# Expert gates of six units fetched from a DRAM copy instead of a matmul, with a reordered attention and expert stage

## The diff under test

The transposed gates are copied to SBUF once (`copy_gates`), and the rounded part and the rest are taken from that copy. SyncE sends each chunk's copy (8 rows of 384 values) to a DRAM scratch, waits, and reads it back with each row broadcast to 64 partitions, in two DMAs for each pair of units, for units 2 to 7; `weigh` reads those from SBUF. Units 0 and 1 keep the matmul. The rounded part of the second chunk is gone. The order on DVE and PE changes with it, `hidden(7)` is done in two halves, a warm-up matmul ahead of the convolution is gone, and in attention the transposed mask is added into `ps_p`/`ps_d` ahead of the scores.

```diff
--- before.py
+++ after.py
@@ -44,6 +44,8 @@
 QUADS = EXPERTS // 4
 HALF = EXPERTS // 2
 UNITS = CHUNKS * QUADS
+BROADCAST = ((2, 4), (4, 6), (6, 8))
+SENT = (0, 1)
 UPS = [(0, 0), (0, 1), (0, 2), (0, 3), (0, 4), (0, 5), (0, 6), (1, 0), (0, 7),
        (1, 1), (1, 2), (1, 3), (1, 4), (1, 5), (1, 6), (1, 7)]
 
@@ -135,6 +137,9 @@
         disp = sb("disp", [TOK, TILES, EXPERTS])
         dT = sb("dT", [LOW_ROW + HALF, CHUNKS, 2 * CTOK], F32R)
         both = sb("both", [LOW_ROW + HALF, QUADS, 2, C], F32R)
+        gT = sb("gT", [HALF, CHUNKS, 2 * CTOK])
+        gates = sb("gates", [128, UNITS, 2 * CTOK])
+        gates_dram = nc.dram_tensor("gates_dram", (CHUNKS, HALF, 2 * CTOK), F32, kind="Internal").ap()
         xd = sb("xd", [128, UNITS, 2 * CTOK])
 
         w12 = sb("w12", [128, 2, EXPERTS, HIDDEN])
@@ -219,6 +224,9 @@
         idx_done, wtop_done = sem("idx_done"), sem("wtop_done")
         disp_ready, dT_psum, dT_high, dT_ready = sem("disp_ready"), sem("dT_psum"), sem("dT_high"), sem("dT_ready")
         both_ready, D_psum, xd_ready = sem("both_ready"), sem("D_psum"), sem("xd_ready")
+        gates_copied = sem("gates_copied")
+        s_sent = [sem(f"s_sent{c}") for c in SENT]
+        s_gates = [sem(f"s_gates{n}") for n in range(len(BROADCAST))]
         gates_up, silu_done = sem("gates_up"), sem("silu_done")
         values_up, hid_ready = sem("values_up"), sem("hid_ready")
         down_done, ysum_ready = sem("down_done"), sem("ysum_ready")
@@ -251,6 +259,17 @@
                 sp.dma_start(w12[:, i, :, :], ffn_in[0, :, c0:c0 + EXPERTS * HIDDEN].rearrange(
                     "k (e h) -> k e h", e=EXPERTS)).then_inc(s_w[i], 16)
             sp.dma_start(w3[:], ffn_in[0, :, 2 * EXPERTS * HIDDEN:FFN_COLS]).then_inc(s_w3, 16)
+            for c in SENT:
+                sp.wait_ge(gates_copied, SENT.index(c) + 1)
+                sp.dma_start(gates_dram[c], gT[:, c, :]).then_inc(s_sent[SENT.index(c)], 16)
+                sp.wait_ge(s_sent[SENT.index(c)], 16)
+                for n, (k0, k1) in enumerate(BROADCAST):
+                    if k0 // QUADS == c:
+                        for h in range(2):
+                            r = h * QUADS + k0 % QUADS
+                            row = gates_dram[c, r:r + k1 - k0].rearrange("(a j) n -> a (j n)", a=1)
+                            sp.dma_start(gates[h * C:(h + 1) * C, k0:k1, :].rearrange("p k n -> p (k n)"),
+                                         row.to_broadcast([C, (k1 - k0) * 2 * CTOK])).then_inc(s_gates[n], 16)
             for c in range(CHUNKS):
                 t = slice(c * CHUNK, (c + 1) * CHUNK)
                 sp.wait_ge(res_ready, c + 1)
@@ -359,7 +378,7 @@
 
             def softmax(c):
                 act.wait_ge(shifted, c + 1)
-                nc.scalar.activation(PT[:, c * CHUNK:(c + 1) * CHUNK, :], ps_b[c][0:TOK, 0:CTOK].rearrange(
+                nc.scalar.activation(PT[:, c * CHUNK:(c + 1) * CHUNK, :], ps_o[c][0:TOK, 0:CTOK].rearrange(
                     "p (t m) -> p t m", t=CHUNK), ACT.Exp).then_inc(exp_done, 1)
 
             def sums_of(c):
@@ -404,10 +423,14 @@
                 act.wait_ge(tanh_done, c + 1)
                 nc.scalar.activation(wtop[:, t], tnh[:, t], ACT.Copy, bias=0.5, scale=0.5).then_inc(wtop_done, 1)
 
+            def copy_gates(c):
+                act.wait_ge(dT_psum, c + 1)
+                nc.scalar.copy(gT[:, c, :], ps_o[c][0:HALF, 0:2 * CTOK]).then_inc(gates_copied, 1)
+
             def high_part(c):
-                act.wait_ge(dT_psum, c + 1)
+                act.wait_ge(gates_copied, c + 1)
                 act.wait_ge(both_ready, 3)
-                nc.scalar.copy(dT[0:HALF, c, :], ps_o[c][0:HALF, 0:2 * CTOK]).then_inc(dT_high, 1)
+                nc.scalar.copy(dT[0:HALF, c, :], gT[:, c, :]).then_inc(dT_high, 1)
 
             def copy_ysum(c):
                 act.wait_ge(down_done, c + 1)
@@ -440,13 +463,14 @@
             copy_uT(1)
             silu(1)
             silu(2)
+            copy_gates(0)
             high_part(0)
             tanh(1)
             silu(3)
             silu(4)
             silu(5)
             silu(6)
-            high_part(1)
+            copy_gates(1)
             silu(7)
             copy_ysum(0)
             copy_ysum(1)
@@ -642,23 +666,36 @@
 
             def low_part(c):
                 dve.wait_ge(dT_high, c + 1)
-                nc.vector.tensor_tensor(dT[LOW_ROW:LOW_ROW + HALF, c, :], ps_o[c][0:HALF, 0:2 * CTOK],
+                nc.vector.tensor_tensor(dT[LOW_ROW:LOW_ROW + HALF, c, :], gT[:, c, :],
                                         dT[0:HALF, c, :].bitcast(F32), ALU.subtract).then_inc(dT_ready, 1)
 
             def weigh(k):
-                dve.wait_ge(D_psum, k + 1)
+                sent = [n for n, (k0, k1) in enumerate(BROADCAST) if k0 <= k < k1]
+                if sent:
+                    dve.wait_ge(s_gates[sent[0]], 32)
+                    spread = gates[:, k, :]
+                else:
+                    dve.wait_ge(D_psum, k + 1)
+                    spread = ps_p[:, 0:2 * CTOK]
                 two = xT[:, chunk_cols(k // QUADS)].rearrange("p (a n) -> p a n", a=1).to_broadcast([128, 2, CTOK])
                 nc.vector.tensor_tensor(xd[:, k, :].rearrange("p (q n) -> p q n", q=2),
-                                        ps_p[:, 0:2 * CTOK].rearrange("p (q n) -> p q n", q=2), two, ALU.mult
+                                        spread.rearrange("p (q n) -> p q n", q=2), two, ALU.mult
                                         ).then_inc(xd_ready, 1)
 
             def hidden(k):
                 dve.wait_ge(values_up, k + 1)
                 dve.wait_ge(silu_done, k + 1)
                 c, j = divmod(k, QUADS)
+                values = ps_up[slot_of(1, k)]
+                if k == UNITS - 1:
+                    for q in range(2):
+                        cols = slice(q * CTOK, (q + 1) * CTOK)
+                        nc.vector.tensor_tensor(hid[:, 2 * j + q, :, chunk_cols(c)], values[:, :, cols],
+                                                sil[:, k, :, cols], ALU.mult).then_inc(hid_ready, 1)
+                    return
                 nc.vector.tensor_tensor(
                     hid[:, 2 * j:2 * j + 2, :, chunk_cols(c)].rearrange("p q h n -> p h q n"),
-                    ps_up[slot_of(1, k)][:, :, 0:2 * CTOK].rearrange("p h (q n) -> p h q n", q=2),
+                    values[:, :, 0:2 * CTOK].rearrange("p h (q n) -> p h q n", q=2),
                     sil[:, k, :, :].rearrange("p h (q n) -> p h q n", q=2), ALU.mult).then_inc(hid_ready, 1)
 
             def add_residual(c):
@@ -678,8 +715,8 @@
             pack_low(3)
             copy_maps()
             stats_in(0)
+            scale_in(0)
             centre_h0(0)
-            scale_in(0)
             copy_yT(0)
             copy_Z(0)
             stats_in(1)
@@ -704,22 +741,21 @@
             scale_x(1)
             best_two(1)
             low_part(0)
+            weigh(0)
             places(1)
-            weigh(0)
             dispatch(1)
             weigh(1)
             hidden(0)
             weigh(2)
-            low_part(1)
             weigh(3)
             hidden(1)
+            hidden(2)
+            hidden(3)
             weigh(4)
-            hidden(2)
             weigh(5)
-            hidden(3)
             weigh(6)
+            weigh(7)
             hidden(4)
-            weigh(7)
             hidden(5)
             hidden(6)
             hidden(7)
@@ -814,23 +850,24 @@
                               start=False, stop=(t == CHUNK - 1), skip_group_check=True)
                 last.then_inc(score_done, 1)
 
+            def transposed_mask(c):
+                pe.wait_ge(mask_ready, 1)
+                two = ident[0:TOK, 0:TOK].rearrange("p (a m) -> p a m", a=1).to_broadcast([TOK, CHUNK, TOK])
+                mm(ps_o[c][0:TOK, 0:CTOK].rearrange("p (t m) -> p t m", t=CHUNK), relmask[:], two,
+                   start=True, stop=False, skip_group_check=True)
+
             def transposed_scores(c):
-
                 pe.wait_ge(Z_ready, c + 1)
-                two = ident[0:TOK, 0:TOK].rearrange("p (a m) -> p a m", a=1).to_broadcast([TOK, CHUNK, TOK])
-                mm(ps_b[c][0:TOK, 0:CTOK].rearrange("p (t m) -> p t m", t=CHUNK), relmask[:], two,
-                   start=True, stop=False, skip_group_check=True)
                 for t in range(CHUNK):
                     tok = slice(c * CTOK + t * TOK, c * CTOK + (t + 1) * TOK)
-                    mm(ps_b[c][0:TOK, t * TOK:(t + 1) * TOK], yT[:, tok], Z[:, tok],
+                    mm(ps_o[c][0:TOK, t * TOK:(t + 1) * TOK], yT[:, tok], Z[:, tok],
                        start=False, stop=False, skip_group_check=True)
 
             def subtract_max(c):
-
                 pe.wait_ge(max_ready, c + 1)
                 for t in range(CHUNK):
                     g = c * CHUNK + t
-                    last = mm(ps_b[c][0:TOK, t * TOK:(t + 1) * TOK],
```

(26 more changed lines are left out.)

## What the kernel has to compute

```python
x = layernorm(h)
logits = x @ gate_w + gate_b                       # 16 experts
probs = softmax(logits)
top_probs, top_idx = top_k(probs, 2)
top_probs = top_probs / sum(top_probs)
dispatch = sum(one_hot(top_idx, 16) * top_probs[..., None], axis=-2)
h1 = einsum('bsd,edh->bseh', x, w1)                # d = 64, h = 128
h2 = einsum('bsd,edh->bseh', x, w2)
expert_out = einsum('bseh,eho->bseo', silu(h1) * h2, w3)
out = h + einsum('bseo,bse->bso', expert_out, dispatch)
```

## Where the time went without the edit

| what | before |
|---|---|
| median of 3 runs (lowest, highest) | 51.59 us (50.1, 51.8) |
| profiled execution: time, span | 50.08 us, 48.3 us |
| PE busy | 43.4 us, 90% of the span |
| DVE busy | 32.1 us, 66% |
| ACT busy | 19.9 us, 41% |
| chain that ended last, by engine | PE 78%, DMA 10%, DVE 3% |
| L932 `spread`, PE, 8 instructions | 3.5 us busy, 440 ns each |
| L651 `weigh`, DVE, 8 instructions | 4.5 us busy, 556 ns each, 2.2 us idle before them, released by L932 |
| L659 `hidden`, DVE, two groups of 3 | 2.9 us busy each, 952 and 951 ns each |

### Profiler output for the unedited kernel

The page is one execution under the profiler, slowest core; times in us unless marked ns, Lnnn a source line. Parts: engine busy times, 40 slices in busy tenths (PEclk is TensorE's granted clock), DMA queues, the critical chain, the costliest instruction groups (busy, mean ns, idle before and its releaser), DMA issues.

```text
span 48.3 us, 1081 instructions
## 1 busy us (share of the span) xinstructions
PE 43.4 (90%) x380; PEld 32.1 (67%) x380; DVE 32.1 (66%) x118; ACT 19.9 (41%) x43; POOL 10.5 (22%) x31
## 2 busy tenths in 40 slices
PE   0999959999979999995999999999999999999900
PEld 0332448487559998774979878698676676678600
DVE  2503989696347557587894998797886886993220
ACT  0811956630309707369689499646000002000200
POOL 3995005406001300296048500000000000000000
PEclk9999999999999999999999999999999999999999
DMA  0579995089999800000000000000000000000011
GB/s 0 28 281 395 373 366 192 0 163 400 421 414 400 366 20 0 0 7 0 0 0 0 0 0 0 0 14 0 0 0 0 0 0 0 0 14 0 0 41 41
DMA packets 1794, 4.75 MB, mean 98 GB/s; under 512 B 701, under 2 KB 766, under 8 KB 1534
## 3 DMA queue, kind: packets, MB, share of 16 engines
q1 hardware_dynamic: 1712, 4.61, 25.9%
q10 hardware_dynamic: 78, 0.08, 1.7%
HBM read 4.59 MB, written 0.10 MB: 97 GB/s over the span
## 4 chain that ended last, share of the span: by engine, by line
PE 78%; DMA 10%; DVE 3%; SPq 2%; issue 1%
PE ps_d L904 13%; DMA tokw<-in_tokw 10%; PE ps_a L895 10%; PE ps_a L766 9%; PE ps_c L895 7%; PE ps_b L895 7%; PE ps_p L932 5%; PE ps_c L813 2%; PE ps_a L806 2%; PE ps_b L801 2%; SPq L239 2%; PE ps_p L863 1%; PE ps_b L833 1%; PE ps_b L825 1%; PE ps_b L821 1%
## 5 line engine op out<-in xcount | busy, mean ns | idle before, releaser
L904 PE MATMUL ps_d<-hid,w 128*64 128x192 f32 x64 | 6.5, 336 | 0.0
L651 DVE TENSOR_TENSOR xd<-ps_p,xT 128x384 f32<-128x384 f32 x8 | 4.5, 556 | 2.2 <-PE ps_p L932 2.2
L737 PE MATMUL ps_d<-warm 128*128 128x512 bf16 x11 | 4.4, 563 | 1.2 <-DVE warm L474 1.2
L414 ACT COPY ysum<-ps_d 128x192 f32<-128x192 f32 x2 | 0.6, 319 | 11.4 <-PE ps_d L904 11.4
L904 PEld LDWEIGHTS ps_d<-hid,w 128*64 128x64 f32 x64 | 4.1, 136 | 1.7 <-issue 1.4
L766 PE MATMUL ps_a<-packed,tokw 128*64 128x192 f32 x48 | 4.3, 330 | 0.5 <-DMA tokw<-in_tokw 0.5
L337 ACT COPY packed<-img 128x336 f32<-128x336 f32 x4 | 3.3, 820 | 3.4 <-DMA img<-in_img 3.3
L766 PEld LDWEIGHTS ps_a<-packed,tokw 128*64 128x64 f32 x48 | 3.3, 137 | 1.4 <-DMA tokw<-in_tokw 0.9
L306 POOL TENSOR_TENSOR rstd<-mv,half_neg 96x2 f32<-96x2 f32 x3 | 2.2, 732 | 7.5 <-DVE mv L529 7.5
L932 PE MATMUL ps_p<-dT,both 40*128 40x384 f32 x8 | 3.5, 440 | 0.0
L737 PEld LDWEIGHTS ps_d<-warm 128*128 128x128 bf16 x11 | 1.3, 130 | 3.1 <-issue 1.6
(11 more groups left out here) (157 smaller groups left out, 88.5 us busy)
## 6 DMA issues: line engine op xcount, KB each, us to landing
w<-in_ffn SPq DMA_DIRECT2D x2, 1024.0 KB, 6.0
img<-in_img SPq DMA_DIRECT2D x4, 344.0 KB, 3.9
w<-in_ffn SPq DMA_DIRECT2D x1, 512.0 KB, 9.4
tokw<-in_tokw SPq DMA_DIRECT2D x1, 416.0 KB, 4.9
out_dram<-res SPq DMA_DIRECT2D x2, 48.0 KB, 1.6
small<-in_small ACTq DMA_DIRECT2D x1, 81.8 KB
small<-in_small SPq DMA_DIRECT2D x1, 52.0 KB, 3.2
```

The lines of the kernel that those rows point to most:

```text
L651: nc.vector.tensor_tensor(xd[:, k, :].rearrange("p (q n) -> p q n", q=2), ps_p[:, 0:2 * CTOK].rearrange("p (q n) -> p q n", q=2), two, ALU ...
L737: mm(free_bank[:, first:first + columns], warm[:, 0:128], warm[:, 0:columns], start=True, stop=True)
L904: last = mm(ps_y[h * C:(h + 1) * C, chunk_cols(c)], w3_of(h * PAIRS + p), hid[:, p, h, chunk_cols(c)], start=(p == 0), stop=(p == PAIRS - 1))
```

## Expected

The prediction took PE to bound the expert stage from 31 us on. Its terms, 1.2 + 0.3 - 0.15 - 0.2, summed to 1.15 us less, so 50.4 us, 80% range 49.3 to 51.6.

## On the chip

New time over old: 1.0114, so slower.

| what | before | after |
|---|---|---|
| median of 10 runs (lowest, highest) | 51.05 us (50.02, 51.8) | 50.84 us (50.54, 52.09) |
| ratio to before, 95% interval | | 1.0114 (1.0073 to 1.0156) |
| profiled execution: time, span | 50.08 us, 48.3 us | 50.66 us, 48.9 us |
| PE busy | 43.4 us | 42.5 us |
| DVE idle ahead of `weigh`, by releaser | 2.2 us, PE `spread` | 3.3 us, DMA of the gates, and 0.5 us, PE `spread` |

The kernel became slower by 1.1%, a difference clear of the runs' noise. The medians point the other way because slow executions of either kernel, most of them with a disturbed TensorE clock, stand in them; every ratio in this text leaves those out, and so rests on 3 of 10 executions of the kernel with early gates, and on 4 of 10, 9 of 13, 3 of 7 and 4 of 5 of the other four in their order.

The account below looks back on a forecast made before the run.

Parts of the forecast that it names:

- six gate matmuls less: Expert stage on PE: six of eight gate matmuls leave, at most 0.26 us each, taken as 0.2 us, 1.2 us less.
- attention part: Attention: the transposed mask, 0.33 us of the chain, moves into the wait for Z; counted once, 0.3 us less.
- one more copy on ACT ahead of the first gate matmul: Start of the expert stage: the first gate matmul waits for one more copy, 0.15 us more after what the order hides.
- waiting for the second chunk's gates: Expert stage: broadcast lands near 37.2 us, PE could start up(1, 4) at about 37; with DVE nearly full, 0.2 us more.
- The engine that bounds the stage: Expert stage: from 31 us on PE sets the end, its matmuls following one another without a gap.
- The first chunk's trip: Expert stage: the first chunk's broadcast, near 32 us, finds slack, since the ups that need it stand later.
- The rival: Expert stage: store and broadcasts take about 3 us each, up(1, 4) over 2 us late, 52.3 us; over 2% slower: 9%.

Follow-up runs that it names:

- the other four: Changed kernel with second chunk's gates by matmul (0.9914), broadcasts from two engines (1.007), or gates in half the bytes (0.9836); kernel before with attention part alone (0.9874).

## Afterwards

### Why the prediction was wrong

The forecast was 50.4 us, 1.15 us less than the 51.59 us it started from; the kernel became 1.1% slower, 0.58 us in the profiled executions. The main cause of the outcome: the second chunk's gates reach the multiplications `weigh(4)` and `weigh(6)` too late from DRAM, and this costs 2.30 us, more than the 1.57 us that the six gate matmuls were worth. Shown by a kernel with the same matmuls, vector work, bytes and order, that only read the second chunk's gates early, out of the first chunk's rows, and so leaves out that chunk's own gates: from the first gate matmul to the last down it took 15.10 us, where the change takes 17.40 us and the kernel before 16.67 us, and it ran at 0.9646 of the time before.

| term of the sum | forecast | measured |
|---|---|---|
| six gate matmuls less | -1.2 us | -1.57 us (16.67 to 15.10 us in the kernel with early gates) |
| attention part | -0.3 us | -0.33 us (`scale_x(0)` at 22.39, then 22.06 us) |
| one more copy on ACT ahead of the first gate matmul | +0.15 us | +0.18 us (its start gained 0.15 us of those 0.33) |
| waiting for the second chunk's gates | +0.2 us | +2.30 us (17.40 against 15.10 us) |
| sum | -1.15 us | +0.58 us |

- **The engine that bounds the stage was right.** PE was full, and what left it was worth 0.26 us for each gate matmul, the upper bound of the forecast, which took 0.2 us; with two matmuls less it was 0.18 us each.
- **The step that failed is the forecast that the gates of units 4 and 5 land near 37.2 us and that waiting costs 0.2 us.** The store was even quicker than forecast (the broadcasts could be issued at 33.77 us, not 34.4). But a 192 KB broadcast was given the fixed time of small ones: it was sized after the 48 KB output store, which lands 1.6 us after its issue. (The forecast's own terms, 34.4 us, two issues of 0.43 us and 1.6 us, give 36.9 us and not 37.2; and it counted 200 KB for a pair of units, where two broadcasts of 192 KB go.) The broadcasts took 3.7 us (median), and the first pair's gates, 384 KB, were there 4.32 us after the first issue, at 38.09 us. PE was ready at 37.28 us, as forecast, and `up(1, 4)` started at 38.79 us: 1.51 us idle. With the second chunk's gates in half the bytes the first pair landed after 3.28 us, the second after 4.55 in place of 5.96 us, and the ratio went from 1.0114 to 0.9836. With the broadcasts issued by two engines at once the landings moved by only 0.15 and 0.17 us. Of the two, the bytes are the part that counts. By an estimate from the halved bytes, 2.2 us of the first landing would stay without any. The trace of the change shows two stretches around the bytes of all four broadcasts in which nothing moved: 1.23 us from the first issue to the first byte, and 0.93 us from the last byte to `weigh(6)`.
- **The second pair was left out of the sum.** Units 6 and 7 got their gates 1.64 us behind units 4 and 5, at 39.73 us. The program has DVE do two weighs that wait for these gates ahead of `hidden(4)`, the product that the second chunk's first downs need: it started at 40.67 us although its values were there at 39.6 us, and PE waited for it once more (0.42 us). `up(1, 6)`, which needs these gates itself, started 0.92 us behind `up(1, 5)`, with early gates 0.65 us. From the first gate matmul to `up(1, 4)` the change took 1.40 us more than the kernel with early gates (10.60 against 9.20 us), and from there to the last down 0.90 us more (6.80 against 5.90); no run took the 0.90 us apart.
- **The first chunk's trip was judged rightly.** Its gates land at 32.64 us and DVE waits 0.83 us for them, but PE doesn't: with only that chunk's gates over DRAM and the second chunk's by matmul PE was busy all through the stage, and the kernel ran at 0.9914 of the time before. That this trip pays is not shown by that ratio, since the kernel has the attention part too.
- **The attention part holds on its own**: alone it ran at 0.9874 (0.9768 to 0.998), and nothing behind it took the gain back (from the first gate matmul to the last down 16.66 us, before 16.67 us). It hid part of the loss: the gates' way alone cost 0.91 us (0.18 + 2.30 - 1.57).
- **The rival was nearly the outcome.** The prediction named store and broadcasts of 3 us each, `up(1, 4)` over 2 us late and 52.3 us, 1.4% above its start of 51.59 us. The broadcasts did take longer than 3 us, the store did not (1.39 us from its issue until the next could be issued), and PE waited 1.5 us for `up(1, 4)`.
- **That the median of 50.84 us lies in the forecast's range of 49.3 to 51.6 us is luck.** The forecast counted down from a median of 51.59 us, of three executions; the median of ten before is 51.05 us, and the execution whose trace it read took 50.08 us. The forecast's change has the wrong sign.

The Trainium skill, page "DMA: Bandwidth & Descriptors", section "Rules for kernel authors", says that two transfers to disjoint halves of the partitions serialize, since both spread over the same 16 DMA engines, and that issuing from several engines saves only issue time. The trace agrees: with two issuing engines, each with one half of the partitions, the last issue started 1.2 us sooner, and the gates landed only 0.15 and 0.17 us sooner.

### What to carry to other kernels

A matmul that only copies a row to many partitions is cheap on a full PE (0.18 to 0.26 us each here), and a trip over DRAM in its place has to be in time for the last user: time every transfer of the chain, the last as well as the first, with its own bytes (384 KB for a pair of units where 12 KB were stored) and not with the time of the smallest DMA of the page. Where the gates were made early enough, as for the first chunk here, the trip did not hold PE up; its gain of 0.18 us (0.36 us of matmuls less 0.18 us for the copy) is read from chains, and the ratios do not show it. And an operation that waits for a late transfer holds back what the program has put behind it on its engine, here `hidden(4)` behind two weighs; look there for the rest of the loss.

### What the runs showed of the hardware beyond the forecast

- The broadcasts arrived at a modest rate: 384 KB (393,216 bytes) in the 1.64 us between the two landings are 240 GB/s. The DMA engines were no less busy for it: 95% at 232 GB/s (35.00 to 38.25 us), where the weights of the same kernel had them fully busy at 414 GB/s (11.00 to 14.70 us). The page's line of what the DMAs moved in each of 40 slices, of the changed kernel, has 396 to 429 GB/s for the weights (slices 10 to 13) and at most 269 GB/s for the broadcasts (slice 30):

```profile
GB/s 0 43 292 407 377 314 182 0 174 396 409 429 412 339 0 0 0 7 0 0 0 0 10 0 136 186 13 10 50 269 221 103 0 0 0 0 0 13 40 40
```

- The time from the first of the second chunk's issues to `weigh(6)` splits in three by the windows view (edges to about 0.1 us):

| kernel | issue to first byte | bytes moving | last byte to `weigh(6)` | sum |
|---|---|---|---|---|
| the change | 1.23 us | 3.80 us | 0.93 us | 5.96 us |
| issued from two engines | 1.13 us | 3.75 us | 0.91 us | 5.79 us |
| half the bytes | 1.25 us | 2.80 us | 0.50 us | 4.55 us |

- A broadcast held SyncE for 0.59 us in the median, the store for 0.32 us, as the tile view of the scratch shows (duration ns min/median/max, first and last start):

```profile
L271 SPq DMA_DIRECT2D gates<-gates_dram x6: 444/594/607, 28.4 to 35.5; - x6
L264 SPq DMA_DIRECT2D gates_dram<-gT x2: 287/318/350, 27.0 to 32.4; - x2
```

- With 96 KB in place of 192 KB for each of the second chunk's four, the median from issue to landing fell from 3.9 us (3.7 us is that of all six) to 2.7 us, not to half.
